# Delta of a routed feed-forward layer as sixteen one-pass products a tile, scaled and summed on three other engines

## What was changed

The sum over routes and the product with v are separated. A route's weight is 0 or 1/4, which needs no low part. So the route matrix is turned instead of u, once a tile and written twice side by side, and it is multiplied with b_t laid out by rank: partitions 0 to 63 hold the high part of the 64 routes' rows, partitions 64 to 127 the low part. One matmul of 512 columns then gives one rank's product in full precision, and a tile takes 16 of them, each into a bank of PSUM of its own (ps_o, ps_turn, ps_acc and the two of ps_vec in turn). Each has to be scaled by its column of v_sum and added up outside TensorE: VectorE does 5 of the 16 with one multiply-add each, ScalarE scales the other 11 into four SBUF slots, and GpSimd adds these one by one to h1, and lastly VectorE's sum. The base product has a group of its own and is added by VectorE. The sum for v_sum is made of two halvings and a reduce of 256 in place of one reduce of 1024. The order of all engines' lists is laid anew, the split of b_t now goes through ScalarE and VectorE in four parts, and some attention banks change places. The masks of the attention stay where they were, on VectorE.

```diff
-        x = shared_a[:, 2 * D:3 * D]
-        struck = shared_a[:, 3 * D:3 * D + NA + TOPK]
-        route = shared_a[:, 3 * D + 128:3 * D + 128 + NA]
-        v_sum = shared_a[:, 3 * D + 256:3 * D + 256 + R]
-        top8 = shared_a[:, 3 * D + 320:3 * D + 328]
-        arrows = shared_a[:, 3 * D + 384:3 * D + 384 + NA + TOPK]
-        squares = shared_a[:, 4 * D:4 * D + AR]
+        squares = shared_a[:, 2 * D:2 * D + AR]
         routed = squares
-        u = shared_a[:, 6 * D:6 * D + AR]
+        part_sum = shared_a[:, 4 * D:6 * D].rearrange("p (t n) -> p t n", t=TT)
+        x = sb("x", [P, D])
+        arrows = sb("arrows", [P, NA + TOPK])
+
+        struck = squares[:, 0:NA + TOPK]
+        top8 = squares[:, P:P + 8]
+
+        route = sb("route", [P, 2, NA])
+        route_t = sb("route_t", [P, TT, P], F32R)
+        v_sum = sb("v_sum", [P, TT, R])
+        scaled_own = sb("scaled_own", [P, 2, D])
         w_emb = shared_a[:, 4 * D:5 * D]
         wc = shared_a[:, 5 * D:6 * D]
...
-        bt_h = sb("bt_h", [P, RC * D], F32R)
-        bt_l = sb("bt_l", [P, RC * D], F32R)
+
+        bt = sb("bt", [P, R * D], F32R)
...
+        by_dve = [2, 5, 8, 11, 14]
+        by_act = [r for r in range(R) if r not in by_dve]
+        ND, NS = len(by_dve), len(by_act)
+
+        NC = ND + 1
+
+        def scaled(t, r):
+            k = (t * NS + by_act.index(r)) % 4
+            return scaled_own[:, k, :] if k < 2 else shared_a[:, (4 + k) * D:(5 + k) * D]
+
+        def slot_before(t, r):
+
+            k = t * NS + by_act.index(r)
+            return k - 3 if k >= 4 else max(i for i in range(2 * NS) if i % 4 == k) + 1 - 2 * NS
...
+        bt_rows = b_t.rearrange("(a r) n -> a r n", r=R)
+        ROWS = R // 4
...
+                        dst = stage[k * NA:(k + 1) * NA, i % 2, :].rearrange("a (r n) -> a r n", n=D)
+                        sp.dma_start(dst, bt_rows[:, 4 * j:4 * j + 4, :]).then_inc(big_in[i % 2], 16)
...
-            def add_bias(b, t):
-                if isinstance(b, int) and b == 0:
-
-                    pool.wait_ge(part_lo, 5)
-                after_apart(pool, stored[t], b, 16, 0)
-                after(pool, h1_ready, b, TT, t + 1)
-                nc.gpsimd.tensor_tensor(result[:, t, :], h1[:, t, :], bias_rows[:, :], ALU.add).then_inc(hb_ready, 1)
-
-            def spread(f, t):
-
-                after_apart(pool, ut_done, f, 2 * TT, 2 * t)
-                after(pool, vsum_ready, f, TT, t + 1)
-                nc.gpsimd.tensor_tensor(u[:, :].rearrange("p (a r) -> p a r", r=R),
-                                        route[:, :].unsqueeze(2).broadcast_to([P, NA, R]),
-                                        v_sum[:, :].unsqueeze(1).broadcast_to([P, NA, R]),
-                                        ALU.mult).then_inc(u_ready, 1)
+            def add_scaled(f, t, r):
+                i = by_act.index(r)
+                if isinstance(f, int) and (f, t, i) == (0, 0, 0):
+
+                    pool.wait_ge(rows_lo, 3)
+                after_apart(pool, scaled_ready, f, TT * NS, t * NS + i + 1)
+                if i == 0:
+                    after_apart(pool, stored[t], f, 16, 0)
+                    after(pool, h1_ready, f, TT, t + 1)
+                    last = h1[:, t, :]
+                else:
+                    after(pool, added, f, TT * NS, t * NS + i)
+                    last = result[:, t, :]
+                nc.gpsimd.tensor_tensor(result[:, t, :], last, scaled(t, r), ALU.add).then_inc(added, 1)
+
+            def join(f, t):
+                after_apart(pool, combined, f, TT * NC, (t + 1) * NC)
+                after(pool, added, f, TT * NS, (t + 1) * NS)
+                nc.gpsimd.tensor_tensor(result[:, t, :], result[:, t, :], part_sum[:, t, :], ALU.add).then_inc(result_ready, 1)
...
-            def ut_hi(f, t, h):
-
-                after(act, (half_done, acc_done)[h], f, TT, t)
-                act.wait_ge(ut_done, f * (2 * TT) + 2 * t + h + 1)
-                nc.scalar.copy(ut_h[:, 4 * h:4 * h + 4, :].rearrange("p c s -> p (c s)"),
-                               ((ps_o[:, :], ps_turn[:, :]), (ps_turn[:, :], ps_o[:, :]))[t][h][:, :]).then_inc(uth_ready, 1)
+            def route_out(f, t):
+
+                after(act, row_done, f - 1, TT * R, (t + 1) * R)
+                act.wait_ge(rt_done, f * TT + t + 1)
+                nc.scalar.copy(route_t[:, t, :], (ps_turn[:, :], ps_turn[:, :])[t][:, 0:P]).then_inc(rt_ready, 1)
+
+            def scale_out(f, t, r, ps):
+                i = by_act.index(r)
+                if i == 0:
+                    act.wait_ge(vsum_ready, f * TT + t + 1)
+                if isinstance(f, int) and (f, t, i) == (0, 0, 2):
+
+                    act.wait_ge(rows_lo, ROWS)
+
+                after_apart(act, added, f, TT * NS, slot_before(t, r))
+                act.wait_ge(row_done, f * (TT * R) + t * R + r + 1)
+                nc.scalar.activation(scaled(t, r), ps, ACT.Copy, scale=v_sum[:, t, r:r + 1]).then_inc(scaled_ready, 1)
 
             def split(i):
-                act.wait_ge(big_in[i % 2], 16 * (i // 2 + 1))
...
-                nc.vector.tensor_scalar(route[:, :], struck[:, 0:NA], -1.0, 1.0 / TOPK, ALU.is_equal,
-                                        ALU.mult).then_inc(route_ready, 1)
+                nc.vector.tensor_scalar(route[:, :, :], struck[:, 0:NA].unsqueeze(1).broadcast_to([P, 2, NA]), -1.0,
+                                        1.0 / TOPK, ALU.is_equal, ALU.mult).then_inc(route_ready, 1)
...
             def sum_arrows(f, t):
+
+                after(dve, scaled_ready, f - 1, TT * NS, (t + 1) * NS)
+                after(dve, combined, f - 1, TT * NC, (t + 1) * NC)
                 dve.wait_ge(routed_ready, f * TT + t + 1)
-                nc.vector.tensor_reduce(out=v_sum[:, :], in_=routed[:, :].rearrange("p (a r) -> p r a", r=R),
+                nc.vector.tensor_tensor(routed[:, 0:AR // 2], routed[:, 0:AR // 2], routed[:, AR // 2:AR],
+                                        ALU.add).then_inc(halved, 1)
+                after_apart(dve, halved, f, 2 * TT, 2 * t + 1)
+                nc.vector.tensor_tensor(routed[:, 0:AR // 4], routed[:, 0:AR // 4], routed[:, AR // 4:AR // 2],
+                                        ALU.add).then_inc(halved, 1)
+                after_apart(dve, halved, f, 2 * TT, 2 * t + 2)
+                nc.vector.tensor_reduce(out=v_sum[:, t, :], in_=routed[:, 0:AR // 4].rearrange("p (a r) -> p r a", r=R),
                                         axis=AX.X, op=ALU.add).then_inc(vsum_ready, 1)
...
-            def ut_lo(f, t, h):
-                dve.wait_ge(uth_ready, f * (2 * TT) + 2 * t + h + 1)
-                nc.vector.tensor_tensor(ut_l[:, 4 * h:4 * h + 4, :].rearrange("p c s -> p (c s)"),
-                                        ((ps_o[:, :], ps_turn[:, :]), (ps_turn[:, :], ps_o[:, :]))[t][h][:, :],
-                                        ut_h[:, 4 * h:4 * h + 4, :].rearrange("p c s -> p (c s)").bitcast(F32),
-                                        ALU.subtract).then_inc(utl_ready, 1)
-
-            def finish(f, t):
-                after(dve, hb_ready, f, TT, t + 1)
-                dve.wait_ge(acc_done, f * TT + t + 1)
-                nc.vector.tensor_tensor(result[:, t, :], ps_acc[:, :], result[:, t, :], ALU.add).then_inc(result_ready, 1)
+            def combine(f, t, r, ps):
+                i = by_dve.index(r)
+                if i == 0:
+                    dve.wait_ge(vsum_ready, f * TT + t + 1)
+
+                    after(dve, result_ready, f - 1, TT, t + 1)
+                    if isinstance(f, int) and (f, t) == (0, 0):
+                        dve.wait_ge(bias_in, 16)
+                    last = bias_rows[:, :]
+                else:
+                    after(dve, combined, f, TT * NC, t * NC + i + 1)
+                    last = part_sum[:, t, :]
+                if isinstance(f, int) and (f, t, i) == (0, 0, 0):
+
+                    dve.wait_ge(rows_lo, ROWS)
+                dve.wait_ge(row_done, f * (TT * R) + t * R + r + 1)
+                nc.vector.scalar_tensor_tensor(out=part_sum[:, t, :], in0=ps, scalar=v_sum[:, t, r:r + 1], in1=last,
+                                               op0=ALU.mult, op1=ALU.add).then_inc(combined, 1)
+
+            def add_base(f, t):
+                after_apart(dve, base_done, f, TT, t + 1)
+                dve.wait_ge(combined, f * (TT * NC) + t * NC + 1)
+                nc.vector.tensor_tensor(part_sum[:, t, :], ps_acc[:, :], part_sum[:, t, :], ALU.add).then_inc(combined, 1)
...
-                    after(pe, result_ready, f, TT, t)
+                    if t == 0:
+                        free((scaled_ready, f - 1, TT * NS, 22))
+                    else:
+                        free((scaled_ready, f, TT * NS, 7))
                 for j, (lhs, rhs) in enumerate(((xt_h, wt_h), (xt_h, wt_l), (xt_l, wt_h))):
                     mm = nc.tensor.matmul(ps_acc[:, :], lhs[:, t, c, :], rhs[:, c * D:(c + 1) * D],
```

(183 more changed lines are left out.)

585 lines of the change are left out of this document (290 added, 295 removed).

## What the kernel has to compute

```python
vecs = jnp.einsum('arh,bsh->bsar', A, x)            # 64 routes x 16
arrows = jnp.linalg.norm(vecs, axis=-1)
_, idx = jax.lax.top_k(arrows, TOPK)                # TOPK = 4
routes = jax.nn.one_hot(idx, 64).sum(-2) / TOPK     # 0 or 1/4
v = jnp.einsum('bsa,bsar->bsr', routes, vecs)
delta = jnp.einsum('bsa,ajr,bsr->bsj', routes, B, v)
base = jnp.einsum('bsh,jh->bsj', x, W) + bias
return base + delta
...
h = h + _L0_ffn_ref(_layernorm(h, axis=-1), ...)
```

## Baseline

| | |
|---|---|
| median of 3 runs | 898.49 us (897.75 to 899.48) |
| profiled execution | 897.85 us, span 896.1 us |
| granted TensorE clock, mean | 0.973 |
| busy: PE | 854.1 us (95%), 4964 matmuls |
| busy: DVE | 647.6 us (72%) |
| busy: ACT | 536.0 us (60%) |
| busy: POOL | 257.2 us (29%) |
| chain that ended last | PE 89%; DVE 3%; ACT 3%; DMA 2%; POOL 1% |
| in that chain: delta matmuls (L1316) | 19% |
| in that chain: turns of u (L1306) | 4% |
| one cast to ut_h on ACT, one ut_l on DVE | 584 ns, 682 ns |

### Profiler output for the unedited kernel

The page is one execution under the profiler, slowest core; times in us unless marked ns, Lnnn a source line. Parts: engine busy times, 40 slices in busy tenths (PEclk is TensorE's granted clock), DMA queues, the critical chain, the costliest instruction groups (busy, mean ns, idle before and its releaser), DMA issues.

```text
span 896.1 us, 18895 instructions
## 1 busy us (share of the span) xinstructions
PE 854.1 (95%) x4964; PEld 673.3 (75%) x4964; DVE 647.6 (72%) x1965; ACT 536.0 (60%) x1724; POOL 257.2 (29%) x407
## 2 busy tenths in 40 slices
PE   4378999999999999999999999999999999999998
PEld 2255878788787878788787878878787887878666
DVE  3365868779686877869687777968677796868654
ACT  2577756566665656666665566656656666656421
POOL 2437322314132321413132141413223141323112
PEclk9658999999999999999999999999999999999999
DMA  6725040220404022030403113040311204040000
GB/s 205 191 62 138 2 98 20 58 59 7 109 1 98 18 64 52 20 95 1 98 18 79 37 39 76 1 107 9 86 30 48 67 5 111 1 98 19 14 12 23
DMA packets 31274, 51.05 MB, mean 57 GB/s; under 512 B 8696, under 2 KB 16888, under 8 KB 31252
## 3 DMA queue, kind: packets, MB, share of 16 engines
q1 hardware_dynamic: 30164, 49.48, 21.4%
q0 software_dynamic: 1088, 1.31, 0.9%
HBM read 9.60 MB, written 8.39 MB: 20 GB/s over the span
## 4 chain that ended last, share of the span: by engine, by line
PE 89%; DVE 3%; ACT 3%; DMA 2%; issue 1%; POOL 1%; SPq 0%; DVEq 0%; POOLq 0%; ACTq 0%
PE ps_vec L1275 20%; PE ps_acc L1316 19%; PE ps_acc L1287 10%; PE ps_vec L1241 9%; PE ps_s L1176 7%; PE ps_t L1195 4%; PE ps_turn L1218 3%; PE ps_o L1218 3%; PE ps_t L1199 2%; PE ps_o L1255 2%; PE ps_turn L1306 2%; PE ps_o L1306 2%; PE ps_vec L1232 1%; PE ps_vec L1117 1%; PE ps_vec L1116 1%
## 5 line engine op out<-in xcount | busy, mean ns | idle before, releaser
L633 ACT ACTIVATE work<-ps_t 128x512 f32<-128x512 f32 x192 | 115.9, 603 | 115.3 <-DVE ps_t L878 113.8
L878 DVE TENSOR_TENSOR ps_t<-ps_t,mask_t 128x256 f32<-128x256 f32 (+1 forms) x192 | 100.0, 521 | 101.5 <-PE ps_t L1195 61.9
L608 ACT ACTIVATE ps_s<-ps_s,row_min 128x128 f32<-128x128 f32 x256 | 88.6, 346 | 85.4 <-DVE row_min L862 83.6
L1176 PE MATMUL ps_s<-k_stack,q_stack 96*128 96x256 f32 x512 | 110.8, 300 | 17.0 <-DMA q_stack<-q_l 9.5
L1176 PEld LDWEIGHTS ps_s<-k_stack,q_stack 96*128 96x128 f32 x512 | 94.9, 196 | 42.2 <-DMA q_stack<-q_l 10.1
L862 DVE CUSTOM_DVE_ANT_0 ps_s<-ps_s,mask 128x256 f32<-128x256 f32 x256 | 118.7, 464 | 0.0
L610 ACT ACTIVATE ps_s<-ps_s,row_min 128x256 f32<-128x256 f32 x256 | 114.5, 447 | 0.0
L859 DVE CUSTOM_DVE_ANT_0 ps_s<-ps_s,mask 128x128 f32<-128x128 f32 x256 | 75.6, 295 | 47.5 <-PE ps_s L1176 43.1
L1275 PE MATMUL ps_vec<-at_h,xt_h 128*128 128x512 f32 x256 | 106.0, 414 | 1.5 <-DVE shared_a L932 1.4
L493 POOL TENSOR_TENSOR shared_a<-shared_a 128x1024 f32<-128x1024 f32 x32 | 62.0, 1936 | 150.7 <-DVE shared_a L939 150.7
L1316 PE MATMUL ps_acc<-bt_h,ut_h 128*128 128x512 f32 x256 | 100.8, 394 | 0.1
(11 more groups left out here) (165 smaller groups left out, 2018.9 us busy)
## 6 DMA issues: line engine op xcount, KB each, us to landing
q_stack<-q_h SPq DMA_DIRECT2D x128, 128.0 KB, 2.3
q_stack<-q_l SPq DMA_DIRECT2D x64, 128.0 KB, 2.3
out<-shared_a SPq DMA_DIRECT2D x32, 256.0 KB, 2.0
k_stack<-k_h SPq DMA_DIRECT2D x128, 32.0 KB, 1.9
shared_a<-a_t SPq DMA_DIRECT2D x2, 1024.0 KB, 7.9
k_stack<-k_l SPq DMA_DIRECT2D x64, 32.0 KB, 1.8
shared_a<-b_t SPq DMA_DIRECT2D x2, 1024.0 KB, 6.0
work<-w_q SPq DMA_DIRECT2D x4, 256.0 KB, 3.8
```

What stands on the lines that cost most here:

```text
L608: nc.scalar.activation(ps_s[:, h % 2, 0:P], ps_s[:, h % 2, 0:P], ACT.Exp, scale=-1.0, bias=row_min[:, c, g, 0:1], accum_out=row_sum[:, c, ...
L633: nc.scalar.activation(dst.rearrange("p g q -> p (g q)"), ps_t[:, :], ACT.Exp, scale=-1.0).then_inc(prob_ready, 1)
L878: nc.vector.tensor_tensor(tiles, tiles, mask_t[:, :].unsqueeze(1).broadcast_to([P, 2 if j < 2 else GROUP, P]), ALU.add).then_inc(masked, 1)
L1176: mm = nc.tensor.matmul(ps_s[:, h % 2, t * S:(t + 1) * S], q_stack[0:STACK, c, g, t, :], k_stack[0:STACK, c, :], start=True, stop=True)
```

## Expected

The prediction took TensorE to bound the loop: about 45 us gained over the loop, less some 8 us given back at the end, net about -37 us, gave 861 us, with a range of 828 to 905 us.

## On the chip

Run time went up by 6.4%.

| | before | after |
|---|---|---|
| median | 898.42 us | 955.42 us |
| ratio to before | | 1.0637, 95% interval 1.0614 to 1.0659 |
| span of the profiled execution | 896.1 us | 953.2 us |
| granted TensorE clock, mean | 0.973 | 0.940 |

A forecast was written before the change was run, and what follows sets the result against it.

The forecast's parts named there:

- TensorE bounds the loop, so every bit of work taken from it shortens the turn: Loop: TensorE, busy 106.29 of 106.4 us, sets the time; its work falls 5.2 us a turn, 83 us in all.
- The moved work leaves ScalarE at 44.5, VectorE at 43.3 and GpSimd at 41.5 us a turn: Loop, per tile: the change adds 5.6 us to ScalarE, 1.6 us to VectorE and 13.6 us to GpSimd.
- A turn takes 49 to 50 us: Loop: with waits on TensorE's 47 us, a turn falls from about 52 to 49 to 50 us, gaining about 45 us.
- TensorE's floor of 47 us: Loop: TensorE's own work in a turn of two tiles after the change, 47 us.
- At the end GpSimd's adds give back some 8 us: At the end: GpSimd's serial adds, 17 us a tile, outlast the old tail of 24 matmuls; some 8 us given back.
- The other side that was named: Loop: GpSimd's chain of adds holds banks, delays small attention steps; turn 54 us, kernel about 935 us; slower given 0.19.

The follow-up runs named there:

- run 34: Not a follow-up run: in "then run 34 us for the two tiles" it is a verb and a duration, of GpSimd's adds at the end of the kernel after.

## Looking back

### Why the prediction was wrong

The prediction was 861 us, faster; the kernel took 955 us. The main cause: the matmuls that the change took from TensorE were worth next to no time by themselves, because a second limit, made of steps of VectorE and ScalarE that TensorE has to wait for, lay right behind TensorE. With a third of the delta matmuls taken out of the kernel before and nothing else changed, 59 us of TensorE work less gave 3.6 us. And the work put in their place lies on those same two engines and, at the end, on GpSimd: with it cut from 512 to 64 columns, 46 of the 57 us lost came back. "Turn" is one turn of the loop, two tiles, measured between layer statistics that come once a tile; it grew from 51.4 to 54.2 us.

1. **TensorE bounds the loop, so every bit of work taken from it shortens the turn.** This is the step that failed. TensorE was busy 106.29 of 106.4 us, and the chain that ended last lay on it for 89%. Both are true, and neither says how close the next chain is. With 16 instead of 24 delta matmuls a tile, 256 matmuls or 59 us of TensorE work less, the kernel before took 895.4 us instead of 899.0 us, and a turn 51.3 instead of 51.4 us. The busy row hardly shows the room: it still reads 102.43 of 106.4 us, since the records cover waits. The waits show it. TensorE's two main waits for the exponential of the attention scores by key grew from 16.6 to 44.9 us, and its wait before the next base product, for the add with which VectorE closes the tile before, from 1.6 to 14.4 us. So in this order of the lists a second limit lay within 0.1 us a turn of the first. With that exponential cut to 64 of 512 columns as well the kernel took 880.0 us, 15.4 us less. That shows the chain through TensorE, VectorE (minimum, mask) and ScalarE (exponential) as one part of this limit, and not as the only one. The turns of u, the smaller part of what was taken from TensorE, were not taken out alone in any run.

2. **The moved work leaves ScalarE at 44.5, VectorE at 43.3 and GpSimd at 41.5 us a turn.** Nearly right: a turn shows 43.7, 43.4 and 38.1 us busy. The prices were off both ways: a scaling took 0.69 us and not 0.60, a multiply-add 0.74 and not 0.69, the sum for v_sum 1.70 and not 1.4, a GpSimd add 1.28 and not 1.41.

3. **A turn takes 49 to 50 us.** It took 54.2 us. The forecast put 2 to 3 us of waits on TensorE's floor of 47 us, and no row stood behind that term; it was 7 us. Totals under 47 us were read as room, where the order in which the engines wait for each other has little. With the scalings on ScalarE and the multiply-adds on VectorE cut to 64 columns, the kernel took 927.9 us, 27.5 us less, nearly all of it in the loop (a turn of 52.5 us). With one engine's cut alone it took 962.5 us (ScalarE) or 948.3 us (VectorE). With GpSimd's adds cut as well it took 909.4 us. So 46 of the 57 us lost are the durations of the moved work. They are not the old work grown slower: the attention's mask took 521 ns before and 519 ns after, its exponential 603 and 600 ns. The other 11 us stay with all three cut short; whether the hand-over of banks, the new order of steps or what is left of the operations makes them is open. An attempt to take the hand-overs out took 1044.0 us, and 979.3 us with the operations cut short, and doesn't settle it: ScalarE stood idle 4 to 5 us at each jump of its loop there, as in no other kernel.

4. **At the end GpSimd's adds give back some 8 us.** Right in kind, too small: the time after the last layer statistics grew by 13.8 us, from 36.0 to 49.8 us. The adds of the last pair begin here (start us, us, engine line, and the idle time before):

```profile
...
915.91 1.29 POOL L527 TENSOR_TENSOR shared_a<-h,scaled_own 128x512 f32<-128x512 f32 x1 [7.97 <-ACT scaled_own L737]
...
```

and the end of the chain that ended last in the kernel after (start us, us, what) goes on from there; the last statistics but one are at 898.42 us:

```profile
...
898.42 0.71 DVE stats L999
...
920.09 0.69 ACT shared_a L737
...
920.85 1.28 POOL shared_a L527
...
922.26 1.28 POOL shared_a L527
...
945.03 1.26 POOL shared_a L527
...
947.46 1.27 POOL shared_a L527
...
```

From 920.85 us on it is one GpSimd add after another, 1.28 us each and 0.13 us between two, for both tiles. The 17 us a tile of the forecast were right (twelve adds 1.41 us apart), and how 8 us came of them it doesn't say. The adds begin only with the first scaled product, 12.5 us after the last statistics, and then run 34 us for the two tiles. With short adds added to the other two cuts the end fell from 49.4 to 38.0 us.

5. **The other side that was named**, a turn of 54 us and 935 us in all because GpSimd's chain holds banks and delays small attention steps, has the right turn by luck, for mostly the wrong reason. With only GpSimd's adds cut short the kernel took 943.7 us, and the turn fell by just 0.5 us.

6. **The clock.** The granted clock fell to a mean of 0.940. A turn at 1.00 took 54.2 us and one at 0.94 took 55.3 us, against 51.6 us for a turn before at 1.00: the drops cost little beside the 2.6 us. They come in a kernel in which TensorE waits more, and with all the moved work cut short the mean was 0.963; that the waits make them isn't shown.

### What to carry to other kernels

A busy bottleneck engine says nothing about what lies right behind it. Before moving work away from it, take work of that kind out of the old kernel and leave all else as it is: here that one edit (a third of the delta matmuls) would have shown 3.6 us instead of 59 us. Where a loop turn is a ring of short steps on three engines, work added to them can lengthen it although each has idle time in total: here a turn took 54.2 us with the full operations on VectorE and ScalarE, each busy 80% of it, and 52.5 us with short ones. And a long serial sum on one engine has to be counted at full length at the end, where little hides it.

### What was not expected of the hardware

- Cutting one engine's work short can make a kernel slower: with ScalarE's scalings at 64 columns it took 962.5 us against 955.4 us. TensorE then waited 17.7 us, in 14 waits, for a step of VectorE for which nothing waits in the kernel after; the mean granted clock was 0.929 against 0.940.
- With the waits for the product banks gone and their scalings fed from SBUF, ScalarE stood idle 4.2 us at every jump of its loop, 50.1 us in twelve times, though the core ran fewer instructions (20177 for 21115). The Trainium skill, "Runtime: NRT & Kernel Launch", section Instruction fetch mechanics, tells of a stall where a taken branch goes to code that isn't loaded; the place of the idle time agrees with it, and why the kernel after has no such stall isn't shown by any run.
- An operation cut from 512 to 64 columns keeps much of its duration: 688 to 313 ns on ScalarE, 742 to 274 ns on VectorE, 1284 to 320 ns on GpSimd.
